# Two attention layers of a four-layer graph network: scores of the next half issued before the last head, eight probability buffers, and matching orders on five engines

## The edit

`probs` and `probs_t` get one buffer per head in place of four, and the semaphore waits that guard their reuse are moved accordingly. The first burst of scores of the next graph goes before the transposes of head 7, which now belong to the graph's own step. On TensorE the other pieces are put in another order; ScalarE and VectorE take their pieces in an order to match: the copies of odd heads stand earlier, the VectorE statistics move away from between the two halves, and the sum `y_sum` comes one step sooner. GpSimd normalises `g-2` before it makes the low part of `o` for `g-1`.

```diff
-        probs = sb("probs", [P, 4, NT, N])
-        probs_t = sb("probs_t", [P, 4, NT * N])
+        probs = sb("probs", [P, H, NT, N])
+        probs_t = sb("probs_t", [P, H, NT * N])
...
 # gpsimd step
-                    if g.has(-1):
-                        o_low(g + -1)
                     if g.has(-2):
                         self.pool_rstd(pool, g + -2)
                         self.pool_normalize(pool, g + -2)
+                    if g.has(-1):
+                        o_low(g + -1)
...
 # tensor step
-                    if now:
+                    if g.is_number(0):
                         scores(g, 0)
-                    if before:
-                        transpose_probs(g + -1, 7)
                     if after:
                         q(g + 1)
+                    if now:
+                        transpose_probs(g, 0)
                     if before:
                         pv(g + -1, 1)
                     if now:
-                        transpose_probs(g, 0)
+                        transpose_probs(g, 1)
                     if before:
                         transpose_recip(g + -1)
                     if after:
                         k(g + 1, 0)
-                    if now:
-                        transpose_probs(g, 1)
-                    if after:
                         k(g + 1, 1)
                     if now:
                         transpose_probs(g, 2)
...
                     if now:
+                        transpose_probs(g, 4)
                         pv(g, 0)
-                        transpose_probs(g, 4)
+                        transpose_probs(g, 5)
...
                         project_out(g + -1, 0)
-                    if now:
-                        transpose_probs(g, 5)
-                    if before:
                         project_out(g + -1, 1)
                     if now:
                         transpose_probs(g, 6)
+                    if after and not g.is_number(-1):
+                        scores(g + 1, 0)
+                    if now:
+                        transpose_probs(g, 7)
...
 # scalar: pt_odd (pt_even on vector likewise)
-                    wait(act, S["pv_done"], g.count(2, h // HG))
+                    wait(act, S["pv_done"], g.count(2, h // HG - 1))
...
                         exps(g, 2)
+                        pt_odd(g, 1)
                     if before:
                         recip_t_copy(g + -1)
                     if now:
                         exps(g, 3)
-                        pt_odd(g, 1)
...
                     if now:
+                        pt_odd(g, 5)
                         exps(g, 6)
                     if g.has(2):
                         self.act_xt_high(act, g + 2, S["v_ps"])
                     if now:
                         exps(g, 7)
-                        pt_odd(g, 5)
...
 # vector: masked_max
-                    wait(dve, S["pt_ps"], g.count(H, h - 3))
+                    wait(dve, S["pt_ps"], g.count(H, h - 7))
...
 # vector step
                     if before:
-                        pt_even(g + -1, 6)
                         recip_sums(g + -1)
-                    if g.has(-2):
-                        y_sum(g + -2)
                     if now:
                         masked_max(g, 0)
                         masked_max(g, 1)
                         masked_max(g, 2)
+                        pt_even(g, 0)
                         masked_max(g, 3)
-                        pt_even(g, 0)
+                    if g.has(-2):
+                        self.dve_stats(dve, g + -2)
                     if before:
                         normalize_o(g + -1)
+                    if now:
+                        pt_even(g, 2)
                     if after:
                         k_copy(g + 1)
-                    if now:
-                        pt_even(g, 2)
-                    if g.has(-2):
-                        self.dve_stats(dve, g + -2)
                     if now:
                         masked_max(g, 4)
                         masked_max(g, 5)
                         masked_max(g, 6)
+                        pt_even(g, 4)
                         masked_max(g, 7)
-                        pt_even(g, 4)
                     if g.has(2):
                         self.dve_xt_low(dve, g + 2)
+                    if before:
+                        y_sum(g + -1)
+                    if now:
+                        pt_even(g, 6)
```

More of the change, by code:

```diff
@@ L726, in transpose_probs @@
                                 ps[:, BANK_PT, kt * N + qt * P:kt * N + (qt + 1) * P],
-                                probs[:, h % 4, qt, kt * P:(kt + 1) * P], ident[:])
+                                probs[:, h, qt, kt * P:(kt + 1) * P], ident[:])
                     last.then_inc(S["pt_ps"], 1)
@@ L741, in pv @@
                                                     v_sb[:, g.par, kt, h * DH:(h + 1) * DH],
-                                                    probs_t[:, h % 4, kt * N:(kt + 1) * N],
+                                                    probs_t[:, h, kt * N:(kt + 1) * N],
                                                     start=(kt == 0), stop=(kt == NT - 1))
@@ L840, in exps @@
                         j = NT * h + qt
-                        last = nc.scalar.activation(probs[:, h % 4, qt, :], probs[:, h % 4, qt, :], ACT.Exp,
+                        last = nc.scalar.activation(probs[:, h, qt, :], probs[:, h, qt, :], ACT.Exp,
                                                     bias=neg_max[:, g.par, j:j + 1], scale=-1.0,
@@ L847, in pt_odd @@
                     act.wait_ge(S["pt_ps"], g.count(H, h + 1))
-                    wait(act, S["pv_done"], g.count(2, h // HG))
-                    nc.scalar.activation(probs_t[:, h % 4, :], ps[:, BANK_PT, :], ACT.Copy
+                    wait(act, S["pv_done"], g.count(2, h // HG - 1))
+                    nc.scalar.activation(probs_t[:, h, :], ps[:, BANK_PT, :], ACT.Copy
                                          ).then_inc(S["pt_odd"], 1)
@@ L914, in masked_max @@
                         last = nc.vector.tensor_tensor_reduce(
-                            probs[:, h % 4, qt, :], ps[:, BANK_S + h % HG, qt * N:(qt + 1) * N],
+                            probs[:, h, qt, :], ps[:, BANK_S + h % HG, qt * N:(qt + 1) * N],
                             mask[:, qt, :], -SCALE, HIGHEST, ALU.add, ALU.min, neg_max[:, g.par, j:j + 1])
@@ L920, in pt_even @@
                     dve.wait_ge(S["pt_ps"], g.count(H, h + 1))
-                    wait(dve, S["pv_done"], g.count(2, h // HG))
-                    nc.vector.tensor_copy(probs_t[:, h % 4, :], ps[:, BANK_PT, :]).then_inc(S["pt_even"], 1)
+                    wait(dve, S["pv_done"], g.count(2, h // HG - 1))
+                    nc.vector.tensor_copy(probs_t[:, h, :], ps[:, BANK_PT, :]).then_inc(S["pt_even"], 1)
                 def recip_sums(g):
```

## What the kernel has to compute

```python
def attention(h, adj, Wq, bq, Wk, bk, Wv, bv, Wo, bo):       # 8 heads of 32
    q, k, v = split_heads(h @ Wq.T + bq), split_heads(h @ Wk.T + bk), split_heads(h @ Wv.T + bv)
    scores = einsum('bhqd,bhkd->bhqk', q, k) * 32 ** -0.5
    scores = where(adj == 0, -inf, scores)
    attn = softmax(scores, axis=-1)
    out = einsum('bhqk,bhkd->bhqd', attn, v)
    return merge_heads(out) @ Wo.T + bo

x = layernorm(x + message_passing(x))     # layer 0
x = layernorm(x + attention(x))           # layer 1
x = layernorm(x + graph_attention(x))     # layer 2
x = layernorm(x + attention(x))           # layer 3
```

## Where the time went without the edit

| what | value |
|---|---|
| time, median of 3 | 1559.81 us (1558.37 to 1562.78) |
| profiled execution | 1558.92 us, span 1557.0 us, mean granted TensorE clock 0.976 |
| PE (TensorE) busy | 1342.5 us, 86% |
| DVE (VectorE) busy | 1069.7 us, 69% |
| ACT (ScalarE) busy | 1032.7 us, 66% |
| POOL (GpSimd) busy | 588.5 us, 38% |
| chain that ended last | ACT 39%, PE 28%, DVE 15%, issue 14% |
| 300 to 700 us, inside layer 1 | PE busy 353.5 us, ACT 288.9 us, DVE 276.1 us, clock 1.00 |

### One profiled run, no edit

How to read it: one execution, slowest core, us unless ns; L and a number is a source line. 1 busy time by engine, 2 the same in 40 slices (tenths; PEclk the granted TensorE clock), 3 DMA queues, 4 the chain that set the end, 5 groups by cost and what they waited for, 6 DMA issues and landing times.

```text
span 1557.0 us, 39679 instructions
## 1 busy us (share of the span) xinstructions
PE 1342.5 (86%) x11768; PEld 1095.0 (70%) x11768; DVE 1069.7 (69%) x3841; ACT 1032.7 (66%) x3187; POOL 588.5 (38%) x912
## 2 busy tenths in 40 slices
PE   6999788888888888888579996888888888888884
PEld 5888666766766767677479885677767676676663
DVE  5888566676766766667469995667667677676673
ACT  3444367677777776777458784676767767777773
POOL 3555413343433433334313333134434334343343
PEclk8999999999999999999779999999999999999998
DMA  4333200001000000000012221000010000100000
GB/s 133 106 116 108 87 15 29 29 28 40 27 27 27 27 35 32 27 27 20 35 61 103 108 98 71 22 29 28 28 40 27 27 27 27 40 27 27 27 21 28
DMA packets 50732, 71.68 MB, mean 46 GB/s; under 512 B 6000, under 2 KB 26096, under 8 KB 50672
## 3 DMA queue, kind: packets, MB, share of 16 engines
q1 hardware_dynamic: 50672, 70.93, 12.7%
HBM read 12.20 MB, written 8.39 MB: 13 GB/s over the span
## 4 chain that ended last, share of the span: by engine, by line
ACT 39%; PE 28%; DVE 15%; issue 14%; DMA 1%; POOL 1%; DVEq 1%; ACTq 1%; SPq 0%; POOLq 0%
ACT probs L841 26%; PE ps L236 12%; PE ps L725 8%; PE ps L712 6%; ACT probs_t L849 5%; DVE stats L431 3%; ACT q_sb L824 3%; DVE probs_t L922 2%; DVE probs L914 2%; ACT xt_h L408 2%; ACT v_sb L831 2%; ACT recip_t L855 1%; PE ps L400 1%; DVE probs L1115 1%; DVE mean_var L439 1%
## 5 line engine op out<-in xcount | busy, mean ns | idle before, releaser
L841 ACT ACTIVATE probs<-probs,neg_max 128x256 f32<-128x256 f32 x1024 | 507.8, 499 | 35.6 <-DVE neg_max L914 35.5
L725 PE MATMUL ps<-ident,probs 128*128 128x128 f32 x2048 | 326.9, 282 | 91.9 <-ACT probs_t L849 87.2
L914 DVE CUSTOM_DVE_ANT_0 probs<-ps,mask 128x256 f32<-128x256 f32 x1024 | 362.7, 420 | 24.5 <-PE ps L712 19.5
L725 PEld LDWEIGHTS ps<-ident,probs 128*128 128x128 f32 x2048 | 221.1, 141 | 211.4 <-ACT probs L841 137.6
L849 ACT ACTIVATE probs_t<-ps 128x512 f32<-128x512 f32 x256 | 151.1, 590 | 292.6 <-PE ps L725 292.6
L922 DVE COPY probs_t<-ps 128x512 f32<-128x512 f32 x256 | 177.0, 692 | 158.7 <-PE ps L725 154.8
L655 POOL TENSOR_TENSOR o_t_l<-o_t,o_t_h 128x512 fp32r<-128x512 f32 x64 | 81.4, 1272 | 333.5 <-ACT o_t_h L861 333.5
L841 ACT ACTIVATION_READ_ACCUMULATOR probs<-probs,neg_max 128x1 f32 x1024 | 195.5, 191 | 0.0
L647 POOL TENSOR_SCALAR recip_rep<-recip,defined 128x256 f32<-128x256 f32 x128 | 59.5, 475 | 316.8 <-DVE recip L927 316.8
L712 PE MATMUL ps<-k_sb,q_sb 32*128 32x256 f32 x2048 | 149.9, 407 | 19.2 <-issue 17.4
L458 POOL TENSOR_SCALAR y_out<-y_sb,mean_var,rstd 128x256 f32<-128x256 f32 x128 | 155.1, 1217 | 16.7 <-POOL rstd L450 16.7
(11 more groups left out here) (181 smaller groups left out, 3396.4 us busy)
## 6 DMA issues: line engine op xcount, KB each, us to landing
x_res<-y_out SPq DMA_DIRECT2D x96, 256.0 KB, 2.3
x_in<-x_res SPq DMA_DIRECT2D x96, 256.0 KB, 2.3
x_in<-in_x SPq DMA_DIRECT2D x32, 256.0 KB, 2.7
out_y<-y_out SPq DMA_DIRECT2D x32, 256.0 KB, 2.2
x_res<-in_L_gnn_W SPq DMA_DIRECT2D x3, 256.0 KB, 5.2
x_res<-in_L_gnn_Wq SPq DMA_DIRECT2D x2, 256.0 KB, 4.6
x_res<-in_L_gnn_Wk SPq DMA_DIRECT2D x2, 256.0 KB, 4.9
x_res<-in_L_gnn_Wv SPq DMA_DIRECT2D x2, 256.0 KB, 5.1
```

The costliest lines, as they stand in the source:

```text
L725: last = nc.tensor.transpose(ps[:, BANK_PT, kt * N + qt * P:kt * N + (qt + 1) * P], probs[:, h % 4, qt, kt * P:(kt + 1) * P], ident[:])
L841: last = nc.scalar.activation(probs[:, h % 4, qt, :], probs[:, h % 4, qt, :], ACT.Exp, bias=neg_max[:, g.par, j:j + 1], scale=-1.0, accum_ ...
L914: last = nc.vector.tensor_tensor_reduce(probs[:, h % 4, qt, :], ps[:, BANK_S + h % HG, qt * N:(qt + 1) * N], mask[:, qt, :], -SCALE, HIGHE ...
```

## Measured

New time over old: 0.9506, so faster.

The changed kernel takes 1483.61 us (median of 4, 1483.21 to 1484.35), beside 1561.04 us for the kernel before in the same comparison: ratio 0.9506, 95% interval 0.9489 to 0.9522. That is 77.4 us or 4.9% less.

What follows compares the result with a forecast made beforehand. No single engine was taken to bound the attention layers; each waits in fixed order. About 17.3 us per graph, 0.5 us less, times 64 graphs is 32 us, giving 1528 us, range 1495 to 1562 us.

Steps and rivals of the forecast that it cites:

- the direction: Whole kernel: faster by over 0.3%, chance 0.72; within 0.3%, 0.10; slower by over 0.3%, 0.18.
- two of the holes: TensorE idle before head 2's and head 6's transposes, behind ScalarE's odd-head copies: 1.3 us per graph, should close.
- The way to the other side: Step boundary: added ordering costs 0.25 us per graph more than the 1.3 us hole it replaces, giving 1576 us.
- the new wait: TensorE before head 7's transposes, waiting for VectorE's copy of head 6: about 1 us, part hidden by the scores burst.
- the subtraction per graph: Attention layers: new orders followed give 17.0 us per graph, about 17.3 with hand-over delays: 0.5 us less.
- my 1.8 us: Attention layers: most time removed per graph by closing holes before heads 2 and 6 and moving the scores burst.
- the burst: Step boundary: scores ahead of head 7's transposes start the next maxima earlier, cutting into ScalarE's 2.72 us hole.
- a wait at head 0: Head 0's transposes wait behind ScalarE's copy of head 7 and an exponential; no size given.
- 0.3 us for hand-overs: Attention layers: delays between engines raise the hand-followed 17.0 us per graph to about 17.3.
- nothing visible outside the steady steps: Buffers, GpSimd's new order and the ends of layers should cost nothing visible.

## Afterwards

### Why the prediction was wrong: the gain was more than twice the forecast

**The main cause.** The change made the attention layers faster because TensorE's in-order stream now has enough other work between most sets of transposes to hide what must happen between them; only before head 7's and head 0's does a wait remain (0.67 and 0.23 us). All eight heads pass through one PSUM bank: transpose head h, copy it out (0.60 us on ScalarE, 0.69 on VectorE), transpose head h+1. Before, only half a projection stood between heads 1 and 2 and between heads 5 and 6, and ScalarE's copies of heads 1 and 5 came behind exponentials. The new TensorE order puts whole pieces there and transposes heads 4 and 5 earlier. TensorE's idle time fell from 2.07 to 1.02 us per graph and the time per graph from 17.78 to 16.67 us; 64 graphs make 71 of the 77 us. With TensorE's old order put back alone, all else as changed, the kernel took 1582.2 us in place of 1483.6, more than the 1561.0 us before the change; with only its transposes of heads 4 and 5 put back, 1539.1 us, and a wait of 1.03 us stood again before head 6's transposes.

**It is one gain of four parts, not a sum.** Put back alone, ScalarE's order gave 1573.4 us, VectorE's 1548.8 us, and four buffers for the transposed probabilities 1612.5 us. With TensorE's order these losses are 99, 90, 65 and 129 us: together 382 us, five times the gain. Each part is needed by the others. The transposes of heads 4 and 0 can go ahead of the products with V without a loss only if the copies have buffers of their own (with four, each of those copies waited 1.8 us); ScalarE can copy head 5 ahead of three other pieces without a loss only if TensorE transposes it early enough (otherwise head 6's transposes waited 1 us). In the kernel with VectorE's old order 0.48 us of TensorE's waiting per graph was for GpSimd's low part of `o`, which in GpSimd's new order stands behind the late normalisation. The four more buffers for the untransposed probabilities are no part of it: without them the kernel took 1484.0 us.

**Right: the direction and two of the holes.** The forecast said that idle time of TensorE behind ScalarE's copies of heads 1 and 5, 1.3 us per graph, would close. Of TensorE's waits in 300 to 700 us none for those copies is left. The way to the other side that I named, that the longer chain at the step's end costs more than those holes, did not come about: it opened 0.90 us per graph against 1.32.

**Right in kind, too large in size: the new wait.** I expected about 1 us before head 7's transposes, since VectorE's copy of head 6 now stands behind the low part of x and the sum. It is there and measures 0.67 us; a second, before head 0's, measures 0.23 us.

**Wrong: the subtraction per graph.** The step that failed is "17.0 us per graph, and about 17.3 with hand-over delays: 0.5 us less". The period measured is 16.67 us, hand-overs and all, so 1.11 us less, more than twice what I subtracted. The new schedule, followed, came out too long on both of its sides, what closes and what opens.

**What closed: 2.0 us per graph, not at most 1.8.** Of my 1.8 us, 1.3 were the holes behind the copies, and those were right (1.32 us). The rest was to come from the burst, and that reason was false, as told below. In its place two waits closed that were not in my list though the profile of before had them: the transposed reciprocals waiting for the copy of Q (0.41 us per graph) and the output projection waiting for the copy of V (0.28 us). The first came back (0.39 us) when TensorE's old order was put back; the second came back in none of the kernels with one part put back, so what closed it stays open.

**What opened: 0.9 us per graph, where the forecast comes to 1.3.** That is 1.8 less the 0.5 subtracted: about 1 us before head 7's transposes, a wait at head 0 without a size of its own, and 0.3 us for hand-overs. Measured are 0.67 and 0.23 us. Hand-overs do cost something: the chain that ended last in the kernel after has eight of them from one engine to another in a graph, 0.02 to 0.12 us each, 0.37 us together (493.4 to 510.1 us). But the idle intervals of a trace, before and after, already contain them. Closed less opened is 1.1 us; TensorE's idle time as a whole fell by 1.05. How much of the surplus 0.4 us was the allowance and how much the schedule itself can't be told, since the forecast gives its steps no times.

**Wrong: the reason given for the burst.** I wrote that the burst of 16 score matmuls of the next graph, "now ahead of head 7's transposes", lets the next maxima start earlier. It was ahead of them before too: in the old timeline the burst starts at 513.62 us and head 7's transposes at 514.70. The order head 6, burst, head 7 is the same in both kernels; only the step in which it is written changed. ScalarE's wait for head 7's transposes fell from 2.72 to 1.69 us, but not because the burst moved. (The title also counts five engines; four engines' orders change, SyncE's does not.)

**Wrong: who did it.** I credited ScalarE's order for the holes and of TensorE's order named only the burst, which had not moved. With ScalarE's new order and all else of the change but TensorE's old order, the kernel took 1582.2 us, slower than the 1561.0 us before.

**The rest.** I had expected nothing visible outside the steady steps, but in the traces the stretch between the attention layers is 5.7 us shorter. The difference lies in its first 30 us: before, TensorE ran 79 matmuls there at a mean granted clock of 0.56, in the kernel after 122 at 0.79. In the kernel before the clock was 0.50, the 1.2 GHz level, from 770 to 795 us, after 5 us with TensorE busy for 1.4; in the kernel after, after 5 us with TensorE busy for 0.8, it was 0.50 from 745 to 750 us and back at 1.00 from 755. All six kernels with one part put back have a short stretch too (181.2 to 182.5 us, in the kernel before 186.9), even those that are slower as a whole, so it does not hang on the gain in the attention layers. What shortens it stays open; GpSimd's new order, which all of them have, was not tried alone. Nor was TensorE's new order with the eight buffers tried alone in the kernel before: the runs show what the change loses without each part, not what each part brings by itself.

**What the notes say.** The Trainium skill (Trainium Architecture — The Big Picture, section "Inside one NeuronCore") says that each engine has its own instruction stream and that they meet only through semaphores. The traces agree as far as they show it, and they show that a stream keeps its order: with heads 4 and 5 put back, head 6's transposes waited 1.03 us while the scores burst, due next, had all its inputs (the last maximum had ended 1.9 us before). The Trainium skill (Perfetto Trace Analysis, section "Optimization Strategy") says that the same gap repeating on the engine that should be saturated can mean that SBUF or PSUM lacks room for the next tile, and names the number of buffers and the tile sizes. The traces agree in part: with four buffers for the transposed probabilities under the new orders TensorE waited 53.2 us for VectorE's copies in 300 to 700 us, with eight 16.1 us. But the repeating gaps of the kernel before (0.83 us before head 6's transposes and 0.49 before head 2's) were a matter of order as well: eight buffers with TensorE's old order, all else as changed, took 1582.2 us.

### What to carry to other kernels

Where work ping-pongs between engines through one buffer, list the gaps between its uses in the in-order stream of the busiest engine, and give each gap at least the length of the copy and of what must run before the next use (here also an exponential, and whatever the copying engine has ahead); then order the other engines to the same sequence, and buy only the buffers that this order makes wait. Test such orders as a whole: here each single part put back cost 65 to 129 us of a gain of 77, three of the four more than all of it. In forecasting, take every idle interval of the busiest engine per period (here 2.07 us), strike those that close and add those that open, and take the difference from the period as measured; the idle intervals of a trace already contain the hand-overs, so no allowance for them comes on top.

### What the runs showed that I had not expected

Hand-overs between engines are short beside the pieces. The chain of the kernel after, in order of time (start us, us, what):

```profile
510.09 0.69 DVE probs_t L921
510.79 0.04 issue
510.83 0.67 PE ps L725 x4
511.50 0.02 issue
511.52 0.04 ACT probs_t L848
...
513.11 0.04 issue
513.16 0.66 PE ps L725 x4
```

From VectorE's copy to TensorE's transposes 0.04 us pass, from TensorE to ScalarE's copy 0.02 us, from the exponential to the transposes 0.04 us; in the kernel before, from ScalarE's copy to TensorE's transposes, 0.14 us. And TensorE was busy for 94% of the time (375.5 of 400 us) in a stage that passes every head through three engines and one bank, at a mean granted clock of 1.00, the 2.4 GHz level.
